# Extra turns in f32 strips: all 32 rows of a strip used, and the max pass's pieces issued in groups of four and three

**Trace summary.** The page is one execution under the profiler, slowest core; times in us unless marked ns, Lnnn a source line. Parts: engine busy times, 40 slices in busy tenths (PEclk is TensorE's granted clock), DMA queues, the critical chain, the costliest instruction groups (busy, mean ns, idle before and its releaser), DMA issues. The chain is left out here.

```text
span 733.0 us, 12308 instructions; the slowest of 8 cores (697.7 to 733.0 us)
## 1 busy us (share of the span) xinstructions
PE 651.4 (89%) x4738; PEld 376.7 (51%) x4738; DVE 435.3 (59%) x1295; ACT 298.4 (41%) x538; POOL 163.5 (22%) x235
## 2 busy tenths in 40 slices
PE   3899779999999999999999999978889349999794
PEld 2578434333333355555555655547566126666573
DVE  3577744445555378788785667415555468883660
ACT  1334012222232366666666766643234104444341
POOL 4166100000000101312214116752345300000132
PEclk9998655555555589999999999999999558999898
DMA  4249999920000035000000000000004747000001
GB/s 105 71 83 86 92 118 202 181 58 1 1 2 0 2 98 130 3 1 2 2 1 2 2 2 3 3 1 1 0 16 108 165 119 188 3 4 3 2 13 52
DMA packets 34661, 35.29 MB, mean 48 GB/s; under 512 B 10263, under 2 KB 30283, under 8 KB 34603
## 3 DMA queue, kind: packets, MB, share of 16 engines
q1 hardware_dynamic: 33707, 34.36, 26.1%
q0 software_dynamic: 896, 0.15, 0.1%
HBM read 25.22 MB, written 9.00 MB: 47 GB/s over the span
## 5 line engine op out<-in xcount | busy, mean ns | idle before, releaser
L1068 DVE TENSOR_REDUCE full_maxes<-full_pM 116x1 f32<-116x444 f32 (+12 forms) x421 | 224.8, 569 | 138.7 <-PE full_pM L928 89.8
L1058 ACT ACTIVATE full_probs<-full_pS 116x696 f32<-116x696 f32 (+4 forms) x320 | 184.7, 628 | 199.7 <-PE full_pS L969 128.8
L928 PE MATMUL full_pM<-full_k_local,full_q_local 111*116 111x401 bf16 (+10 forms) x352 | 131.5, 399 | 1.3 <-DVE full_maxes L1068 1.2
L997 PE MATMUL full_pO<-full_probs,v_far 116*32 116x348 f32 (+4 forms) x1280 | 123.4, 462 | 0.1
L981 PE MATMUL full_pS<-full_q_local,full_k_local 114*116 114x348 bf16 (+4 forms) x512 | 105.2, 284 | 2.3 <-ACT full_probs L1058 1.7
L928 PEld LDWEIGHTS full_pM<-full_k_local,full_q_local 111*116 111x116 bf16 x352 | 47.1, 145 | 88.1 <-DVE full_maxes L1068 75.5
L981 PEld LDWEIGHTS full_pS<-full_q_local,full_k_local 114*116 114x116 bf16 (+1 forms) x512 | 60.0, 133 | 21.1 <-ACT full_probs L1058 10.0
L928 PE MATMUL full_pM<-k_extra,q_extra 18*116 18x444 f32 x138 | 61.0, 967 | 2.9 <-DVE full_maxes L1068 1.4
L1451 DVE CUSTOM_DVE_ANT_0 band_masked<-band_pM,mask_q 128x256 bf16<-128x256 f32 (+1 forms) x138 | 48.8, 404 | 14.1 <-issue 13.2
L1440 ACT ACTIVATE band_probs<-band_pS 128x1024 f32<-128x1024 f32 (+2 forms) x40 | 37.6, 941 | 42.3 <-PE band_pS L1377 41.8
L969 PE MATMUL full_pS<-q_extra,k_extra 19*111 19x232 f32 (+1 forms) x256 | 49.3, 745 | 3.7 <-DMA q_extra<-full_flipped 3.7
(11 more groups left out here) (209 smaller groups left out, 870.6 us busy)
## 6 DMA issues: line engine op xcount, KB each, us to landing
full_k_local<-k_parts SPq DMA_DIRECT2D x6, 601.5 KB
full_q_local<-q_parts SPq DMA_DIRECT2D x12, 217.5 KB, 14.6
band_q_op<-q_parts SPq DMA_DIRECT2D x18, 145.0 KB, 3.1
band_k_op<-k_parts SPq DMA_DIRECT2D x18, 145.0 KB, 3.2
q_parts<-proj_b_parts SPq DMA_DIRECT2D x4, 348.0 KB, 4.0
k_parts<-proj_b_parts SPq DMA_DIRECT2D x4, 348.0 KB, 6.0
full_k_local<-k_parts SPq DMA_DIRECT2D x6, 200.5 KB
x_mid<-in_L_attn_a_x SPq DMA_DIRECT2D x1, 1160.0 KB
```

The costliest lines, as they stand in the source:

```text
L928: mm = pe.matmul(bank[0:QW, 0:p.width], queries(s, h, p.tile * QW, QW, False), keys(h, p.key, p.width, False), start=True, stop=not p.diag ...
L997: mm = pe.matmul(pO[VW * h:VW * (h + 1), unit.lo:unit.width], v_sb[0:rows, unit.tile, g * HG + h], probs[0:rows, u % 2, h, unit.lo:unit.wi ...
L1058: act.activation(probs[0:rows, u % 2, 2 * pair:2 * pair + 2, unit.lo:unit.width], pS[0:rows, pair, :, unit.lo:unit.width], ACT.Exp).then_i ...
L1068: dve.reduce_max(maxes[:, p.turn, p.head * SEG_TILES + p.tile, p.part:p.part + 1], bank[0:QW, 0:p.width], AX.X).then_inc(ring_read, 1)
```

**Starting point.**

- time, median of 3 runs: 735.04 us
- profiled execution's own time: 734.76 us
- its span, slowest core (core 1): 733.0 us
- spans of the eight cores: 713.8, 733.0, 706.8, 702.5, 697.7, 715.8, 703.1, 705.1 us
- mean granted TensorE clock of the same cores: 0.857, 0.83, 0.867, 0.873, 0.886, 0.856, 0.878, 0.876
- PE busy: 651.4 us (89%)
- DVE busy: 435.3 us (59%)
- ACT busy: 298.4 us (41%)
- POOL busy: 163.5 us (22%)

**Task.**

```python
def reference(x, ...):                       # x: 4 x 2048 x 256, f32
    x = x + attn_a(layernorm(x), ...)        # causal attention, 16 heads of 16, ALiBi bias
    x = x + ffn(layernorm(x), ...)
    x = x + attn_b(layernorm(x), ...)        # banded attention, window 64
    x = x + ffn(layernorm(x), ...)
    return x

def attn_a(x, Wq, Wk, Wv, Wo):
    scores = einsum('bhqd,bhkd->bhqk', q, k) / sqrt(16)
    scores = scores - dist * slopes[h]       # slopes 2 ** (-8 h / 16), causal
    out = einsum('bhqk,bhkd->bhqd', softmax(scores), v)
    return out @ Wo.T
```

**Patch.** The operands of the extra turns now take all 32 partitions of a strip instead of 18 (max pass) or 19 (scores). In the pieces of the first turn TensorE waits once for each four pieces, for the banks of all four; in the ring, before an extra turn's piece that falls in bank 0, it waits until every earlier bank has been read, so that three pieces go out together. Nothing else is touched; the maxima's row is zero until it is written.

```diff
 STRIP = P // HG
 STRIP_FIXED = D + len(Q_CHUNKS)
-STRIP_ROWS = STRIP_FIXED + 1

-        def strip(h, maxima):
-            first = h % HG * STRIP
-            return slice(first, first + (STRIP_ROWS if maxima else STRIP_FIXED))
+        def strip(h):
+            return slice(h % HG * STRIP, (h % HG + 1) * STRIP)

         def queries(s, h, first, width, maxima=True):
             if s == EXTRA:
-                return q_extra[strip(h, maxima), h // HG, first:first + width]
+                return q_extra[strip(h), h // HG, first:first + width]

         def keys(h, first, width, maxima=True):
             if first < FAR_PART:
-                return k_extra[strip(h, maxima), h // HG, first:first + width]
+                return k_extra[strip(h), h // HG, first:first + width]

                 if use.kind == "piece":
                     s, g = TURNS[use.what.turn]
+                    if s == EXTRA and use.place % RING_BANKS == 0:
+                        pe.wait_ge(ring_read, use.place)

             for at, p in enumerate(lead_pieces):
-                wait_past(pe, ring_read, at - LEAD_BANKS + 1)
+                if at % HG == 0:
+                    wait_past(pe, ring_read, at + HG - LEAD_BANKS)
                 piece_into(lead_bank(at), p)
```

**Forecast.** TensorE at half clock was taken to bound the extra turns' score pass. From 733 us, 35 and 28 us of clock gain gave 670; the drained ring's cost brought it to 677 us, range 660 to 740.

**Outcome.** The kernel now needs 0.65% less time.

| | before | after |
|---|---|---|
| time, median of 3 | 735.04 us | 730.37 us (729.10 to 730.46) |
| ratio, 95% interval | | 0.9935 (0.9907 to 0.9964) |
| span of the profiled execution's slowest core | 733.0 us (core 1) | 728.4 us (core 5) |
| spans of the eight cores | 697.7 to 733.0 us | 718.6 to 728.4 us |
| mean granted clock of the eight cores | 0.830 to 0.886 | 0.865 to 0.880 |

The account below looks back on a forecast made before the run.

Parts of the forecast that it names:

- TensorE bounds the extra turns at half clock: From 120 to 256 us core 1's score pass keeps TensorE busy 136 of 136 us at clock 0.50.
- Zero rows, which fill the array, bring the clock back: In the extra turns, operands filling more of the array should carry every core back to full clock, as on core 4.
- The clock rises near 120 us in the changed kernel: On all cores full clock starts near 120 us; the 60 us before 180 give 28 us more.
- The drained ring costs about 0.4 us a group, 8 us in all, partly hidden: In the ring's 20 groups, TensorE's 1.84 us and VectorE's 1.67 us hardly overlap already; draining loses 8 us, some hidden.
- Each microsecond at full clock is worth 35/76, 0.46 us, and without the drain the kernel takes 670 us: From core 4 against core 1: 76 us at full clock saves about 35; 733 - 35 - 28 = 670 us.
- The strongest way to a slower kernel: Zero rows leave clock unmoved, drain costs 8 us, cores stay 0.50 to 256 us: 743 us; slower by over 1%: 0.14.

**Why the clock was foreseen in part and the time was not.**

The main cause of the small gain is the drained ring: the wait, ahead of every third piece of an extra turn, until VectorE has read all three banks of the ring. (A piece is a matmul of the max pass.) The drain takes back what the 32 rows bring: with the drain taken out and all else kept, the kernel took 689.1 us, and with the drain and the 32 rows 729.5 us, on the same chip. The whole change took 730.4 us on its own chip, where the kernel before took 735.0. The forecast was 677.

- **TensorE bounds the extra turns at half clock.** Right. In the stretch from 166 to 254 us of the slowest core it was busy for 88 of 88 us at a clock of 0.50, and on cores whose clock rose at most 13 us after the last extra piece, the same work, some 440 matmuls, took 50 to 56 us. The Trainium skill ("TensorE: Matmul & The Clock Gate", What's actually happening) says that the gate follows how busy TensorE has lately been. This trace shows that an engine with no idle time in the record can stay at 1.2 GHz for 88 us, so "busy" can't be read off the busy share alone; the measurement decides.
- **Zero rows, which fill the array, bring the clock back.** Right, and it is the rows that do it: with the 32 rows alone, seven of eight cores rose from 1.2 to 2.4 GHz between 124 and 144 us and one at 176, where the eight had risen between 176 and 260. With the grouped waits alone they rose between 204 and 244. The rows of the scores matter first (32 rows there alone: all cores at 176 to 180 us, 712 to 716 us), those of the pieces only beside them (alone: 184 to 260 us, 740 us in one execution). But the rows are not all. The forecast took it from the fall of the clock with the first 18-row pieces that their rows were the cause; with 32 rows it fell just as well (0.53 from 78 to 92 us before, 0.51 after).
- **The clock rises near 120 us in the changed kernel.** Wrong, and the reason is the interplay that the sum left out. The drain holds TensorE idle for 18.5 us between 88 and 190 us, and in that stretch the clock stayed at 0.50 on every core, with 32 rows and, in the kernel with the grouped waits alone, with 18 and 19. It rose at 192 to 200 us, 4 to 11 us after the last drained group. The same operands without the drain rose at 124 to 152 us. With the drain kept and only the first turn's grouping undone, one core of eight came back for some of the time from 156 to 164 us and fell again among the drained groups. The forecast had TensorE's idle time hold the clock only in its case where the zero rows do nothing. That the drain holds the clock down is shown; that it does so by the idle time is inferred.
- **The drained ring costs about 0.4 us a group, 8 us in all, partly hidden.** This is the step that failed. It rested on the reading that three pieces on TensorE and their maxima on VectorE "hardly overlap even before". They did overlap: a new set of three pieces began every 2.53 us, although its matmuls (1.84 us) and its maxima (1.67 us) add up to 3.51 us. Drained, the period is 3.65 us, 1.1 us more a group, 22 us over the ring's 20 groups, and what stands behind the blocked wait in TensorE's order, the score matmuls, waits too. At one and the same clock the stretch of the pieces grew from 78 to 102 us: 24 us, three times the forecast. The clock held down makes up the rest of the 40 us: without the drain the stretch takes 62 us.
- **Each microsecond at full clock is worth 35/76, 0.46 us, and without the drain the kernel takes 670 us.** Somewhat too high, and 19 us too low: without the drain it took 689.1 us. Two cores whose clock rose at 124 us, with the rows and no drain, ended their extra scores at 199.5 us; three cores of the kernel before, whose clock rose at 176 to 180 us, ended them at 220.0 to 221.6. That is 0.38 to 0.41 us for each microsecond. The sum also started from 698 us, the quickest of these three cores (the others took 702.5 and 703.1). And the clock came back later than at 120 us: at 153 us on the slowest core of that profile, which took 692.7 us. So of the 53 us between 677 and 730, some 32 are the drain (40 measured, 8 forecast) and some 19 this step, as far as times from two chips can be added.
- **The strongest way to a slower kernel.** It supposed that the rows do nothing and priced the drain at 8 us, 743 us in all. The grouped waits on the old rows took 763 us, 3.85% over the kernel before on the same chip: the same term, too small again.

Grouping had little to gain here in any case. The four heads' score matmuls, eight instructions of 232 columns, took 1.13 us at half clock with 19 rows and take 1.13 us with 32, and three pieces took 1.84 us both before and after. The Trainium skill ("TensorE: Matmul & The Clock Gate", The mechanism) says that matmuls in different row groups of the array overlap. The trace agrees: single matmuls of a set last 0.9 to 1.1 us, and six of them fit in 1.84 us.

**What to carry to other kernels.**

Where TensorE is always busy and yet at 0.50, look at how many of the 128 rows its operands fill; zero rows that are already in memory cost no time per matmul here (967 ns mean for a matmul of a piece with 18 rows, 967 ns with 32) and moved the clock. Before a ring is drained to start work in groups, price the wait by the full cycle of producer and consumer, and by all that stands behind it on an in-order engine, and reckon with the clock, which here stayed down as long as the drain lasted on 23 of 24 cores, in three kernels. Test the parts of a change alone. This diff held a gain (689.1 us without the drain, where the kernel before took 720.8 to 758.1 on the same chip) and a loss of nearly 6% (729.5 against 689.1).

**What was not expected of the hardware.**

- The clock's return can differ widely between cores: with one and the same program and 18 and 19 rows, the eight cores rose at 176, 176, 180, 180, 184, 216, 216 and 260 us, and the slowest sets the time. With 32 rows in the scores alone all eight rose within 4 us of each other.
- Rows of zeros count. They add nothing to any sum, and yet with nothing else changed they moved the rise from 176 to 260 us to 124 to 144 on seven of eight cores. They did not keep the clock from falling at the first pieces, near 78 us.
- The two kinds of matmul add up: 32 rows in the pieces alone moved nothing (one execution), in the scores alone moved the rise to 176 to 180 us, in both to 124 to 152 us on fifteen of sixteen cores, in two kernels without the drain. How the chip weighs them is not shown; that zeros and idle time act through one and the same measure of the array's use is an inference from these runs.
